# Layer norms in four PSUM banks, weight products of the attention stages beside the norms and in the tail of the layers

## What was changed

All norms work in one set of four banks: mean, variance and 1/sqrt of a piece share a bank (banks 4 to 7, and 0 to 3 for the two norms ahead of a cross-attention). The other four take folds, which PE now issues behind the norm's variance products and ahead of any wait for the norm's end. The cross-attention's folds come in 8 units of 512 columns instead of 16 pieces of 256; DVE copies its half between the norm's scalings, ACT its half behind the norm. `kx` no longer waits for the norm, and its place in SBUF moves off the norm's buffers. L1's folds move to the norm ahead of the first feed-forward, whose gate products wait for them, and its `kx` no longer waits for the feed-forward's last sequence. Of the self-attention folds of L3, the first quarter moves into the drain of the last Mamba layer, two quarters behind that layer, one behind the norm's variances. The norm behind the final norm starts piece by piece, the feed-forward starts with the norm's first piece, and ACT loads the table for gelu ahead of waiting for the norm. The loads of the first self-attention are signalled in two halves.

```diff
@@ -132,12 +132,14 @@
                 ph[n] = dict(first=(k == 0), seqs=BATCH * k, folds=folds, **sems)
 
         instances("self", SELF, [("self0", 0), ("self3", WBANKS)])
-        instances("cross", CROSS, [("cross0", 0), ("cross1", 16), ("cross3", 24)])
+        instances("cross", CROSS, [("cross0", 0), ("cross1", 4), ("cross3", 8)])
+        for n, fold_bank, kx_bank in (("cross0", 4, 4), ("cross1", 0, 0), ("cross3", 4, 4)):
+            ph[n].update(fold_bank=fold_bank, kx_bank=kx_bank)
         instances("ff", FFN, [("ff0", 0), ("ff3", 0)])
...
         ln = phase("ln", LN)
         for k, n in enumerate(("ln01", "ln02", "ln03", "ln31", "ln32", "ln33")):
-            ph[n] = dict(k=4 * k, ready=(ln["done"], 4 * k + 4), **ln)
+            ph[n] = dict(k=4 * k, ready=(ln["done"], 4 * k + 4), bank=0 if n in ("ln02", "ln32") else 4, **ln)
...
@@ -173,70 +175,85 @@
 
         def ln_tensor(pe, s, before):
             xn, cent, sq = ln_buffers()
-            if before:
-                pe.wait_ge(*before)
             for c in range(4):
-                if not before:
-                    pe.wait_ge(ld[f"x{c}"], 16)
-                nc.tensor.matmul(ps[:, c, :], mean_w[:], tokens(2 * c, 2), start=True, stop=True).then_inc(s["mean"], 1)
+                pe.wait_ge(*before[c])
+                nc.tensor.matmul(ps[:, s["bank"] + c, :], mean_w[:], tokens(2 * c, 2), start=True, stop=True).then_inc(s["mean"], 1)
             for c in range(4):
                 pe.wait_ge(s["sq"], s["k"] + c + 1)
-                nc.tensor.matmul(ps[:, 4 + c, :], mean_w[:], sq[:, c, :], start=True, stop=True).then_inc(s["var"], 1)
-
-        def ln_scalar(act, s, before=None):
+                nc.tensor.matmul(ps[:, s["bank"] + c, :], mean_w[:], sq[:, c, :], start=True, stop=True).then_inc(s["var"], 1)
+
+        def ln_scalar(act, s):
             xn, cent, sq = ln_buffers()
             for c in range(4):
                 act.wait_ge(s["cent"], s["k"] + c + 1)
                 nc.scalar.activation(sq[:, c, :], cent[:, c, :], ACT.Square).then_inc(s["sq"], 1)
             for c in range(4):
                 act.wait_ge(s["var"], s["k"] + c + 1)
-                nc.scalar.activation(ps[:, c, :], ps[:, 4 + c, :], ACT.Ln, bias=EPS).then_inc(s["lnv"], 1)
+                nc.scalar.activation(ps[:, s["bank"] + c, :], ps[:, s["bank"] + c, :], ACT.Ln, bias=EPS).then_inc(s["lnv"], 1)
                 act.wait_ge(s["lnv"], s["k"] + c + 1)
-                nc.scalar.activation(ps[:, c, :], ps[:, c, :], ACT.Exp, scale=-0.5).then_inc(s["rstd"], 1)
-
-        def ln_vector(dve, s, g, b):
+                nc.scalar.activation(ps[:, s["bank"] + c, :], ps[:, s["bank"] + c, :], ACT.Exp, scale=-0.5).then_inc(s["rstd"], 1)
+
+        def ln_center(dve, s):
             xn, cent, sq = ln_buffers()
             for c in range(4):
                 dve.wait_ge(s["mean"], s["k"] + c + 1)
                 nc.vector.tensor_tensor(cent[:, c, :].rearrange("p (a t) -> p a t", a=2), tokens(2 * c, 2),
-                                        ps[:, c, :].rearrange("p (a t) -> p a t", a=2), ALU.subtract).then_inc(s["cent"], 1)
+                                        ps[:, s["bank"] + c, :].rearrange("p (a t) -> p a t", a=2), ALU.subtract).then_inc(s["cent"], 1)
+
+        def ln_scale(dve, s, c, g, b):
+            xn, cent, sq = ln_buffers()
+            dve.wait_ge(s["rstd"], s["k"] + c + 1)
+            nc.vector.scalar_tensor_tensor(cent[:, c, :], cent[:, c, :], vec(g), ps[:, s["bank"] + c, :], ALU.mult, ALU.mult).then_inc(s["xhat"], 1)
+            dve.wait_ge(s["xhat"], s["k"] + c + 1)
+            nc.vector.tensor_scalar(xn[:, 2 * c:2 * c + 2, :].rearrange("p a t -> p (a t)"), cent[:, c, :], vec(b), None, ALU.add).then_inc(s["done"], 1)
+
+        def ln_vector(dve, s, g, b):
+            ln_center(dve, s)
             for c in range(4):
-                dve.wait_ge(s["rstd"], s["k"] + c + 1)
-                nc.vector.scalar_tensor_tensor(cent[:, c, :], cent[:, c, :], vec(g), ps[:, c, :], ALU.mult, ALU.mult).then_inc(s["xhat"], 1)
-                dve.wait_ge(s["xhat"], s["k"] + c + 1)
-                nc.vector.tensor_scalar(xn[:, 2 * c:2 * c + 2, :].rearrange("p a t -> p (a t)"), cent[:, c, :], vec(b), None, ALU.add).then_inc(s["done"], 1)
-
-
-
-
-
-        def fold_pieces(groups):
-            cols = HEADS // groups * P
-            return [(g, c) for g in range(groups) for c in range(0, cols, BANK)], min(cols, BANK)
-
-        def fold_tensor(pe, a, b, groups, parts, full, freed, past, k):
-
-            pieces, n = fold_pieces(groups)
-            a = a[:].rearrange("p g c -> p (g c)")
-            b = b[:].rearrange("p g c -> p (g c)")
-            for g, c in pieces:
-                if k >= 4:
-                    pe.wait_ge(freed[k % 2], past // 2 + (k - 4) // 2 + 1)
-                at = g * (HEADS // groups * P) + c
-                nc.tensor.matmul(ps[0:parts, k % 4, 0:n], a[:, g * parts:(g + 1) * parts], b[:, at:at + n], start=True, stop=True).then_inc(full, 1)
-                k += 1
-            return k
-
-        def fold_copy(eng, copy, par, dst, groups, parts, full, freed, past, k, scale):
-            pieces, n = fold_pieces(groups)
-            dst = dst[:].rearrange("p h c -> p (h c)")
-            for g, c in pieces:
-                at = g * (HEADS // groups * P) + c
-                if k % 2 == par:
-                    eng.wait_ge(full, past + k + 1)
-                    copy(dst[0:parts, at:at + n], ps[0:parts, k % 4, 0:n], scale).then_inc(freed[par], 1)
-                k += 1
-            return k
+                ln_scale(dve, s, c, g, b)
+
+
+
+
+
+        UNITS = 8
+
+        def fold_tensor(pe, s, groups, weights):
+
+            pe.wait_ge(*weights)
+            per = HEADS * P // groups
+            for u in range(UNITS):
+                a, b = (wk2, bq2) if u < 4 else (wv2, bo2)
+                a = a[:].rearrange("p g c -> p (g c)")
+                b = b[:].rearrange("p g c -> p (g c)")
+                if u >= 4:
+                    pe.wait_ge(s["foldm_d"] if u % 2 else s["foldm_a"], s["folds"] + (u - 4) // 2 + 1)
+                n = min(per, BANK)
+                for at in range((u % 4) * BANK, (u % 4 + 1) * BANK, n):
+                    g = at // per
+                    mm = nc.tensor.matmul(ps[0:CTX_DIM, s["fold_bank"] + u % 4, at % BANK:at % BANK + n], a[:, g * CTX_DIM:(g + 1) * CTX_DIM], b[:, at:at + n], start=True, stop=True)
+                mm.then_inc(s["foldm_full"], 1)
+
+        def fold_copy(eng, copy, s, u, scale):
+            dst = m2 if u < 4 else vo2
+            dst = dst[:].rearrange("p h c -> p (h c)")[0:CTX_DIM, (u % 4) * BANK:(u % 4 + 1) * BANK]
+            eng.wait_ge(s["foldm_full"], 2 * s["folds"] + u + 1)
+            copy(dst, ps[0:CTX_DIM, s["fold_bank"] + u % 4, :], scale if u < 4 else 1.0).then_inc(s["foldm_d"] if u % 2 else s["foldm_a"], 1)
+
+        def fold_scalar(act, s, scale):
+            for u in range(0, UNITS, 2):
+                fold_copy(act, act_copy, s, u, scale)
+
+        def ln_fold_vector(dve, lnp, g, b, s, scale):
+            ln_center(dve, lnp)
+            ln_scale(dve, lnp, 0, g, b)
+            ln_scale(dve, lnp, 1, g, b)
+            fold_copy(dve, dve_copy, s, 1, scale)
+            ln_scale(dve, lnp, 2, g, b)
+            fold_copy(dve, dve_copy, s, 3, scale)
+            ln_scale(dve, lnp, 3, g, b)
+            fold_copy(dve, dve_copy, s, 5, scale)
+            fold_copy(dve, dve_copy, s, 7, scale)
...
@@ -291,21 +308,31 @@
                 for st in range(STEPS):
                     slot(b, st)
 
-        def self_tensor(pe, s, lnp, weights):
-            B = self_buffers()
-            pe.wait_ge(*weights)
-            pe.wait_ge(*lnp["ready"])
-            for k in range(WBANKS):
+        FOLD_ORDER = (2, 0, 1, 3)
+
+        def self_fold_tensor(pe, s, turns):
+            for n in turns:
+                k = FOLD_ORDER[n]
                 for i in range(4):
-                    g, where = 4 * (k % 2) + i, ps[:, k, i * P:(i + 1) * P]
+                    g, where = 4 * (k % 2) + i, ps[:, n, i * P:(i + 1) * P]
                     if k < 2:
                         mm = nc.tensor.transpose(where, wk1[:, g, :], ident[:])
                     else:
                         for o in range(2):
                             mm = nc.tensor.matmul(where[:, 64 * o:64 * o + 64], bq1[:, g, o * P:(o + 1) * P], ident[:, 64 * o:64 * o + 64], start=True, stop=True)
                 mm.then_inc(s["fold_full"], 1)
+
+        def self_fold_copy(eng, copy, s, n, signal):
+            k = FOLD_ORDER[n]
+            eng.wait_ge(s["fold_full"], s["folds"] + n + 1)
+            copy(m1[:, 4 * k:4 * k + 4, :].rearrange("p h c -> p (h c)"), ps[:, n, :], 1.0 if k < 2 else 0.125).then_inc(signal, 1)
+
+        def self_tensor(pe, s, lnp, weights):
+            B = self_buffers()
+            pe.wait_ge(*weights)
             pe.wait_ge(s["fold_free"], (s["folds"] + WBANKS) // 2)
```

(122 more changed lines are left out.)

## The computation

```python
def _L0_xattn_ref(x, context, ...):            # L3 is the same with its own weights
    x = x + attention(layer_norm(x, g1, b1), layer_norm(x, g1, b1), wq1, wk1, wv1, wo1, bo1)   # 16 heads of 64
    x = x + attention(layer_norm(x, g2, b2), context, wq2, wk2, wv2, wo2, bo2)
    x = x + geglu_ff(layer_norm(x, g3, b3), w_ff1, b_ff1, w_ff2, b_ff2)    # a * gelu(gate) @ w2 + b2
    return x
...
x = _L0_xattn_ref(x, ctx_768, ...)
x = _L1_xattn_ref(x, ctx_768, ...)             # cross-attention, 16 heads of 8, plus x
x = _L2_xattn_ref(x, ctx_768, ...)             # prepend 64 rows, h = h + mamba_block(rmsnorm(h)) four times, rmsnorm, drop the rows
x = _L3_xattn_ref(x, ctx_768, ...)
```

## Baseline

| what | value |
|---|---|
| time, median of 3 (lowest to highest) | 2499.34 us (2499.03 to 2500.17) |
| the profiled execution's own time, its span | 2500.98 us, 2499.2 us |
| mean granted TensorE clock | 0.964 |
| busy PE / DVE / ACT / POOL | 89% / 78% / 55% / 57% |
| chain that ended last | PE 48%, DVE 30%, issue 17%, ACT 2%, POOL 2%, DMA 0% |
| first norm: first mean product, end of the variance products, end of its last write | 4.33 us, 14.21 us, 18.11 us |
| first feed-forward: end of its last product | 544.08 us |
| norm ahead of L3's self-attention: the same | 1960.24 us, 1971.27 us |
| L3's second norm: first mean product; first `kx` product behind it | 2306.34 us, 2326.83 us |
| last norm: first mean product; first gate product behind it | 2440.51 us, 2451.69 us |

### One profiled run, no edit

How to read it: one execution, slowest core, us unless ns; L and a number is a source line. 1 busy time by engine, 2 the same in 40 slices (tenths; PEclk the granted TensorE clock), 3 DMA queues, 4 the chain that set the end, 5 groups by cost and what they waited for, 6 DMA issues and landing times.

```text
span 2499.2 us, 36084 instructions
## 1 busy us (share of the span) xinstructions
PE 2215.0 (89%) x13420; PEld 1183.0 (47%) x13420; DVE 1941.6 (78%) x2259; ACT 1362.7 (55%) x2980; POOL 1432.4 (57%) x694
## 2 busy tenths in 40 slices
PE   7999989899768888888888888888887699999898
PEld 5666654575423333333333333333332466666456
DVE  4666656637459998999989999899999376665674
ACT  3555443433356675766757766667664354554333
POOL 2333322203258988888989889889887143333130
PEclk8999999999879999999999999999998799999999
DMA  3000010010000000000000000000000000000000
GB/s 123 1 1 1 1 43 36 0 72 8 11 0 1 1 1 7 14 1 1 1 7 14 1 1 1 7 3 1 1 1 1 1 1 1 1 1 1 0 1 17
DMA packets 9402, 24.17 MB, mean 10 GB/s; under 512 B 1360, under 2 KB 5808, under 8 KB 8208
## 3 DMA queue, kind: packets, MB, share of 16 engines
q1 hardware_dynamic: 9232, 21.87, 2.4%
HBM read 20.82 MB, written 1.05 MB: 9 GB/s over the span
## 4 chain that ended last, share of the span: by engine, by line
PE 48%; DVE 30%; issue 17%; ACT 2%; POOL 2%; DMA 0%; DVEq 0%; POOLq 0%; ACTq 0%
DVE ps L1182 13%; DVE arena L1187 8%; PE ps L315 6%; PE ps L332 6%; PE ps L356 5%; PE ps L343 5%; PE ps L597 3%; PE ps L975 3%; PE ps L907 3%; DVE arena L667 2%; PE ps L363 2%; PE ps L320 2%; DVE arena L665 2%; PE ps L572 2%; PE ps L561 2%
## 5 line engine op out<-in xcount | busy, mean ns | idle before, releaser
L1261 POOL TENSOR_TENSOR arena<-arena 128x1280 f32<-128x1280 f32 x256 | 757.5, 2964 | 134.8 <-DVE arena L1187 134.8
L1187 DVE TENSOR_TENSOR_SCAN arena<-arena,ps 128x640 f32<-128x640 f32 x512 | 761.2, 1487 | 17.7
L975 PE MATMUL ps<-arena,rep 32*128 32x320 f32 x2048 | 422.8, 489 | 145.8 <-DVE arena L1187 137.4
L1123 ACT ACTIVATE arena<-ps 128x638 f32<-128x638 f32 x512 | 358.4, 700 | 315.8 <-PE ps L967 306.0
L530 POOL TENSOR_TENSOR arena<-arena 128x1024 f32<-128x1024 f32 x128 | 242.3, 1893 | 447.7 <-DVE arena L465 447.7
L1182 DVE TENSOR_TENSOR ps<-ps,arena 128x640 f32<-128x640 f32 x512 | 415.3, 811 | 27.7 <-PE ps L975 27.0
L967 PE MATMUL ps<-arena,rate 32*128 32x320 f32 x2048 | 423.4, 490 | 4.2 <-POOL arena L1235 4.2
L245 DVE COPY arena<-ps 128x512 f32<-128x512 f32 x448 | 296.6, 684 | 123.4 <-PE ps L356 74.7
L421 ACT ACTIVATE arena<-ps,arena 128x256 f32<-128x256 f32 x512 | 235.5, 472 | 275.0 <-DVE arena L459 275.0
L242 ACT ACTIVATE arena<-ps 128x512 f32<-128x512 f32 (+2 forms) x416 | 222.0, 535 | 276.7 <-PE ps L577 110.6
L975 PEld LDWEIGHTS ps<-arena,rep 32*128 32x128 f32 x2048 | 157.3, 186 | 414.6 <-DVE arena L1187 330.0
(11 more groups left out here) (147 smaller groups left out, 3270.2 us busy)
## 6 DMA issues: line engine op xcount, KB each, us to landing
bq<-in_bq SPq DMA_DIRECT2D x5, 1024.0 KB, 5.8
bo<-in_bo SPq DMA_DIRECT2D x3, 1024.0 KB, 8.3
m<-in_mtaps SPq DMA_DIRECT2D x4, 512.0 KB, 4.2
resid<-in_x SPq DMA_DIRECT2D x4, 256.0 KB, 4.2
wk<-in_wk SPq DMA_DIRECT2D x2, 512.0 KB, 4.2
wv<-in_wv SPq DMA_DIRECT2D x2, 512.0 KB, 7.1
wo<-in_wo SPq DMA_DIRECT2D x2, 512.0 KB, 8.0
wf<-in_wf SPq DMA_DIRECT2D x2, 512.0 KB, 8.9
```

What stands on the lines that cost most here:

```text
L975: mm = nc.tensor.matmul(ps_u(n, k), rep[rows, q * 8:q * 8 + 8, :].rearrange("p e n -> p (e n)"), B["u"][rows, p, i, :], start=True, stop=True)
L1123: nc.scalar.activation(B["da"][:, n % DEEP, :, 1:SEQ], ps_dt_pair[:, :, 1:SEQ], ACT.Exp).then_inc(s["da"], 1)
L1187: nc.vector.tensor_tensor_scan(whole(B["h"], n % HDEEP), whole(B["da"], n % DEEP), ps_dbu(n), 0.0, ALU.mult, ALU.add).then_inc(s["h"], 1)
L1261: nc.gpsimd.tensor_tensor(both, both, B["csb"][:, p:p + 1, :].to_broadcast([P, 4, SEQ]), ALU.mult).then_inc(s["hc"], 2)
```

## Expected

Stages run in series with PE idle 4.04 us until each norm's last write, so edge savings leave the span: 3.8 + 6.3 + 5.1 + 6.6 + 10.2 + 5 = 37 us, taken as 36: 2463 us, range 2456 to 2472.

## Measured

Change in run time: -1.6%.

The kernel after takes 2459.32 us (median of 4, 2457.88 to 2459.94) against 2499.76 us of the kernel before (median of 4): a ratio of 0.9836, 95% interval 0.9824 to 0.9848, or 40.4 us less. The profiled execution of the kernel after took 2457.88 us, with a span of 2456.1 us and a mean granted TensorE clock of 0.973 (before: 0.964). The profiled execution of the kernel before took 2500.98 us, so the two traces lie 43.1 us apart, a little more than the medians.

What follows compares the result with a forecast made beforehand.

Steps and rivals of the forecast that it cites:

- First self-attention: First self-attention: folds of about 9 us start when the variances end, near 14.3, putting the keys at 24.0: 3.8 us gained.
- Cross-attentions: Edges ahead of both cross-attentions: `kx` starts near 370.3 instead of 376.60 in the first, 6.3 us gained; about 5.1 in L3.
- L1 and the first feed-forward: L1's `kx` follows the feed-forward's last products, 8.6 us gained; its folds hold back the feed-forward by about 2.0: 6.6 net.
- L3's self-attention: L3's self-attention: keys 0.8 us behind the norm, norm 1.9 us earlier, drain folds keep the clock up: 10.2 us gained.
- Last feed-forward: Last feed-forward: the 1.28 us table load leaves the path, gates and values run warm ahead of norm's end: 5 us.
- Mamba: The Mamba layers: claimed not to change, so no term in the sum.
- The way to the other side: Long stages: denser PE work lowers their clock by 2%, giving back over 37 us, near 2505 us; chance of slower 0.02.

## Afterwards

### Why the prediction was right, and where it was not

The forecast was 2463 us, 2456 to 2472, and the kernel took 2459.3 us, 40.4 us or 1.6% less than before. The reason given, that the stages run in series, so that what leaves the edge between a norm and the stage behind it leaves the span, is what the traces show: the stretches that hold a norm got 48.5 us shorter, and the attention loops kept their times, 281.78 us for the first self-attention in both. That the number came out this close is in part luck, as the misses had opposite signs. Between the two traces the first self-attention gave 7.6 us more than forecast, the other edges together 3.9 us more, and a cross-attention at full clock 1.7 us more; the Mamba layers, forecast unchanged, took 7.1 us back.

**Main cause.** In the kernel before, PE stood idle for 4.04 us until each norm's last write, and the clock granted behind that idle time was the lower one: the query half of the first self-attention's folds (the products of weights alone) took 6.93 us, and the first keys 6.67 us. In the kernel after the folds run in that time, and in the first self-attention the clock stays up: the same products take 1.89 and 1.90 us, the keys 3.69 us. Two things are in this, and they can be told apart. With the idle time of the kernel before filled with products that nobody reads, and nothing else changed, the kernel took 2482.5 us, 18 us less by the medians and 20 by the ratio; in its trace the stretches with a norm gave 21.1 us. Outside Mamba it spent 28.1 us at half clock, where the kernel before spent 81.1 and the kernel after 22.8, so little of the clock's cost was left. The other 27.4 us of the 48.5 come, but for some 2.7 us at most, with the work that moved: folds beside the norm, `kx` ahead of the norm's end or right behind the feed-forward, the piecewise start of the norm behind the final norm, gates from the norm's first piece on. Single parts of the move were not tried apart. The Trainium skill's page "TensorE: Matmul & The Clock Gate" (Part 1, what's actually happening) says that a gate sets PE's clock by how busy PE has been, 1.2 GHz when idle and 2.4 GHz when busy; the trace agrees, with a granted clock of 0.84 from norm 2 to the first `kx` product before and 1.00 after.

**First self-attention: forecast 3.8 us, measured 8.7 to the first keys and 11.4 to the first output projection.** This term was mis-sized. The forecast took the folds' 9 us as their cost and moved them; they were 9 us only because the clock was down. After, they end with the norm (the norm's last write ends at 17.66 us, DVE's last copy begins at 18.17), and the keys follow at 19.10 us and not at the forecast 24.0. The norm itself ended 0.45 us earlier than before, which is in the 8.7. Keys that run at full clock give 3.0 us more, which the forecast did not count.

**Cross-attentions: forecast 6.3 and 5.1 us, measured 6.8 and 5.6.** Here the forecast had priced the folds at full clock, and it held within half a microsecond: `kx` began 14.9 us behind the norm's first product in both, forecast 15.4 us.

**L1 and the first feed-forward: forecast 6.6 us net, measured 7.3.** L1's `kx` followed the feed-forward's last product, as forecast, where it had come 8.6 us behind it. The folds did hold back the feed-forward: the gates began 14.98 us behind the norm's start, before 11.18 us. But these 3.8 us were in part made up, as the first gates took 1.97 us at full clock and not 3.75: the last product ended 56.8 us behind the norm's start, before 55.5. So the folds cost 1.3 us and not the forecast 2.0.

**L3's self-attention: forecast 10.2 us, measured 11.7, with one step wrong.** The forecast had the keys directly behind the norm, 7.8 us earlier, and the norm 1.9 us earlier through its piecewise start. That makes 9.7 us; the other 0.5 us is not worked out and can only stand for the clock. Counted from Mamba's last output product, the norm ended 2.7 us earlier, the keys followed it by 0.85 us, and so began 10.5 us earlier. The wrong step is the clock. The forecast held that the folds in the drain of the last Mamba layer keep PE's clock up at about no cost. They did not: the granted clock was 0.51 while the drain's quarter ran and 0.50 behind it. The timeline of the kernel after:

```profile
1923.91 3.61 PE L322 MATMUL ps<-ident,bq 128*128 128x64 f32 x16 [0.81 <-DVE arena L1211]
...
1927.45 1.30 PE L1030 MATMUL ps<-arena,red 128*32 128x320 f32 x8
...
1929.41 2.47 PE L1043 MATMUL ps<-arena,w_o 128*128 128x320 f32 x4 [0.66 <-issue]
...
1946.03 1.89 PE L322 MATMUL ps<-ident,bq 128*128 128x64 f32 x16
...
1951.02 5.38 PE L342 MATMUL ps<-arena,m 128*128 128x256 f32 x16 [3.10 <-DVE m L262]
```

The quarter in the drain (first row) takes 3.61 us, against 1.89 us for the one behind the norm's variances (fourth row), and the last reduction (L1030) and the output product (L1043) behind it still take 1.30 and 2.47 us, as they did before (1.29 and 2.47). The drain's quarter also put off the last reduction: it starts at 1927.45, while GpSimd's last operation had ended at 1926.81, and before the change it followed within 0.1 us. So this quarter cost 0.6 us instead of nothing. The keys (L342) ran at a mean granted clock of 0.68 and took 5.38 us; PE had idled for 3.10 us between the folds' last quarter and the end of DVE's copy.

**Last feed-forward: forecast 5 us, measured 5.7.** The table load ended before the norm did, and gates and values ran ahead of the norm's end.

**Mamba: forecast no change, measured 7.1 us more in the profiled execution.** This step failed, and it took back what the first self-attention gave beyond its forecast. Two things are in it. In the second layer one DVE operation with two inputs in SBUF took 3.53 instead of 0.80 us, because GpSimd's operation began 0.03 us ahead of it and not 0.23 us behind it, and PE idled behind DVE. In the seven traces of both kernels and their variants all nine such operations that began behind GpSimd's took 3.41 us or more, and none of the other 215 more than 0.83. With Mamba's start put off by 13 copies on DVE the operation was not held and the second layer took 308.18 us, where the unchanged kernel's second trace had 311.57: 3.4 us. The Trainium skill's "GPSIMD Engine Reference" (Specifications) says that GpSimd shares its SBUF interfaces with VectorE and that the two contend where a DVE instruction has two SBUF inputs; the trace agrees, 3.53 us being about GpSimd's 2.88 and DVE's 0.80 in a row. The rest goes with the clock: 110.3 us of Mamba ran at half clock against 99.8, and the length of these stretches changes between runs of one kernel (behind the same wait in the first layer 10.2 us in one trace of the kernel after and 13.7 in another). The Trainium skill's page "TensorE: Matmul & The Clock Gate" (Part 1, what's actually happening) says that the activity window is free-running, so that one kernel shows different numbers of slow products from run to run; the two traces of the unchanged kernel agree. Mamba's code of the kernel before took 1278.3 us with its start put off by 13 copies and 1280.3 us with the norms' waits filled, against 1277.4, so part of the 7.1 us is no effect of the changed code; how much is not shown. What stays open is why DVE's operation was issued later, 0.40 us on the chain against 0.17 before, in both traces of the kernel after: the copies that removed this moved Mamba's start and also the later instructions' places in DVE's program, and the two were not tried apart.

**The way to the other side**, a clock lowered by the denser PE work in the long stages, did not come: the mean granted clock rose from 0.964 to 0.973, and the first self-attention's loop took 281.78 us at 1.00 in both.

### What to carry to other kernels

Work that depends on no data of the stage belongs into the waits of the stage ahead, and its price there is to be read at the clock it will run at: here the same query folds took 6.93 us behind an idle PE and 3.79 us at full clock. Before moving work, fill the wait with products that nobody reads; here that alone returned 18 to 20 of the 40 us with four lines and no new banks or buffers, and it tells what the moving has left to win. A long stage that is not touched can still shift: Mamba took from 1277.4 to 1285.5 us over seven traces, so a sum over edges should have a term for it.

### What the runs showed of the hardware

- There are stretches in which a busy PE did not get the higher clock. In the kernel before, the busy times of the query folds of the first self-attention:

```profile
20.20:27.00 6.80, 6.71 (x32) 6.52 (x31) 0.75 (x2) 0.60 (x1) 0.00 (x0) 0.50 0.40 151
```

  PE was busy for 6.71 of 6.80 us and the granted clock was 0.50 from end to end. The cross-attention's folds of the same kernel did get it, while they ran: behind the same 4.04 us of idle time the first sixteen took 6.45 us and the next sixteen 3.62. What makes the difference is not shown. In the kernel after, the fold quarter in the drain and what follows it:

```profile
1922.40:1923.90 1.50, 0.70 (x8) 0.13 (x9) 1.36 (x1) 0.00 (x0) 0.00 (x0) 1.00 0.00 0
1923.91:1927.45 3.54, 3.54 (x16) 3.42 (x17) 0.00 (x0) 0.00 (x0) 2.90 (x1) 0.51 0.00 0
1927.45:1929.41 1.96, 1.30 (x10) 0.23 (x9) 0.49 (x1) 0.00 (x0) 0.00 (x0) 0.50 0.00 0
1929.41:1932.70 3.29, 3.29 (x6) 2.05 (x7) 0.00 (x0) 0.00 (x0) 0.00 (x0) 0.50 0.00 0
...
1946.03:1947.90 1.87, 1.87 (x17) 1.75 (x15) 1.80 (x5) 1.84 (x4) 0.00 (x0) 1.00 0.00 0
```

  Here the clock is at 1.00 until the drain's quarter begins, and at 0.50 to 0.51 for the 8.8 us that follow, with PE busy for 8.13 of them; ahead of the quarter PE had been busy for 0.70 of 1.50 us. The quarter behind the norm's variances, which PE ran right behind 3.70 us of variance products, was at 1.00 throughout (last row).
- A DVE operation with two SBUF inputs that begins 0.03 us behind a GpSimd operation of 2.88 us takes 3.53 us; begun 0.23 us ahead of it, it takes 0.80 us and GpSimd's takes 3.34. In seven traces the order of the two starts told the held operations from the others without exception, 9 of 224.
